# Graph-attention layers of a fused kernel: sums of squares on ScalarE, and other places for small steps in the engines' orders

## The diff under test

The weights' sums of squares (ten, for the bound) go from VectorE to ScalarE, with a semaphore of their own, and the context's squares from graphs 0 and 1 to graphs 1 and 2. VectorE takes the low half of a context group ahead of other work, in the first groups and in step 3, and makes the last weight halves and the constants later; TensorE waits for each weight chunk alone in its first step. The count, place and list matmuls stand at other points of the steps, and VectorE's list step behind a tile of the ending. GpSimd gathers context rows between the two halves of the indirect adds.

```diff
--- before.py
+++ after.py
@@ -224,10 +224,10 @@
                         ).then_inc(s.x_in[h], 16)
     s.sp_x = sp_x
 
-    def pool_x1(e, b):
+    def pool_x1(e, b, tiles=range(NT)):
 
         rows, first = rows_of(b)
-        for t in range(NT):
+        for t in tiles:
             if t % (NT // 2) == 0:
                 e.wait_ge(s.x_in[t // (NT // 2)], (b + 1) * 16)
             e.indirect_dma_start(out=s.x1[:, t], out_offset=None, in_=rows, element_offset=first,
@@ -903,6 +903,7 @@
         argmax_made, argmax_turned, argmax_ready, argmax_out = (
             sem("argmax_" + x) for x in ("made", "turned", "ready", "out"))
         verdict = kept.enter_context(nc.semaphore("verdict"))
+        weights_squared = sem("weights_squared")
         index_in, bound_made, bound_spread = sem("index_in", True), sem("bound_made"), sem("bound_spread_made")
 
 
@@ -994,8 +995,10 @@
             cols = slice(h * HALF, (h + 1) * HALF)
             e.matmul(z, b1_rows[:], b1s[:, cols], start=True, stop=False)
             for kk in range(KD):
-                if kk == KD // 2 and between:
-                    between(e)
+                if between:
+                    between(e, kk)
+                if n == 0:
+                    e.wait_ge(w1_lo, kk + 1)
                 for i, (w, x) in enumerate(PARTS):
                     ins = e.matmul(z, hT[w][:, u, kk, r * P:(r + 1) * P], w1s[x][:, kk, cols], start=False,
                                    stop=(kk == KD - 1 and i == 2))
@@ -1188,6 +1191,9 @@
                 e.indirect_dma_start(out=cx[:, r], out_offset=None, in_=a.ctx, element_offset=b * N * FI,
                                      in_offset=bass.IndirectOffsetOnAxis(ap=ctx_list[:, r:r + 1], axis=0)
                                      ).then_inc(cx_in, 16)
+
+        def pool_places(e, b):
+
             e.wait_ge(table_out, (b + 1) * 16)
             for t in range(NT):
                 e.indirect_dma_start(out=s.index[:, b, t:t + 1], out_offset=None, in_=place_dram[b],
@@ -1195,14 +1201,15 @@
                                      ).then_inc(slot_in, 16)
 
 
-        def dve_bound_weights(e, i):
+        def act_bound_weights(e, i):
 
             part = w0s[0][:, i] if i < KI else w1s[0][:, :, (i - KI) * FO:(i - KI + 1) * FO]
             part = part.bitcast(F32)
             junk = s.products if i < KI else s.products.rearrange("p (c o) -> p c o", c=KD)
             col = Q_W0 + i if i < KI else Q_W1 + i - KI
-            done(e.tensor_tensor_reduce(out=junk, in0=part, in1=part, scale=1.0, scalar=0.0, op0=ALU.mult,
-                                        op1=ALU.add, accum_out=bounds[:, col:col + 1]))
+            if i:
+                e.wait_ge(weights_squared, i)
+            e.activation(junk, part, ACT.Square, accum_out=bounds[:, col:col + 1]).then_inc(weights_squared, 1)
 
         def dve_bound_rest(e):
             done(e.tensor_tensor_reduce(out=q[:, 0:H], in0=b0[:], in1=b0[:], scale=1.0, scalar=0.0, op0=ALU.mult,
@@ -1213,6 +1220,7 @@
         def dve_bounds(e):
 
             e.wait_ge(att_in, 64)
+            e.wait_ge(weights_squared, KI + H)
             dve_bound_rest(e)
             dve_leads(e)
             e.wait_ge(cs_squared, B * NT // 2)
@@ -1322,8 +1330,8 @@
                         g, t0, n = LOADS_AT[b, S]
                         for t in range(t0, t0 + n):
                             sp_lead(e, g, t)
-                    if b < 2:
-                        sp_square(e, b * SLOTS + S)
+                    if b in (1, 2):
+                        sp_square(e, (b - 1) * SLOTS + S)
                     if S == 2:
                         if b + 1 < B:
                             sp_places(e, b + 1)
@@ -1373,17 +1381,23 @@
 
                 for par in y_out:
                     e.wait_ge(par, (b + 1) * (CT // 2 * 16))
-                s.pool_x1(e, b)
+                s.pool_x1(e, b, range(NT // 2))
+                if b + 2 < B:
+                    pool_rows(e, b + 2)
+                s.pool_x1(e, b, range(NT // 2, NT))
 
             k.pool(e)
             pool_twice(e, 0)
             pool_rows(e, 0)
+            pool_places(e, 0)
             pool_twice(e, 1)
             for b in range(B):
                 if b:
                     x1(b - 1)
+                if b == 0:
+                    pool_rows(e, 1)
                 if b + 1 < B:
-                    pool_rows(e, b + 1)
+                    pool_places(e, b + 1)
                 if b + 2 < B:
                     pool_twice(e, b + 2)
             e.wait_ge(h_lo, B * NQ * KD)
@@ -1447,31 +1461,38 @@
             dve_argmax(e, 1)
             w1_low(3)
             dve_argmax_rows(e, 1)
-            s.dve_consts(e)
-            for c in range(4, KD - 1):
-                w1_low(c)
+            w1_low(4)
             dve_turned(e, 0)
             for c in range(KD):
+                if c == KD - 1:
+                    dve_turned(e, 1)
                 dve_layer0(e, 0, c)
                 if c:
                     dve_low0(e, 0, c - 1)
-                if c == 2:
-                    w1_low(KD - 1)
+                if c == 3:
+                    w1_low(5)
             dve_low0(e, 0, KD - 1)
-            dve_turned(e, 1)
 
             def graph(b):
                 before, last = b - 1, b == B - 1
+                if b == 1:
+                    e.wait_ge(weights_squared, KI + H)
                 for S in range(SLOTS):
                     g, cs = chunks_of(b, S)
                     for c in cs:
                         dve_layer0(e, g, c)
+                        if b == 0 and S == 0 and c:
+                            w1_low(5 + c)
+                    if b == 0 and S == 2:
+                        s.dve_consts(e)
                     for c in cs[:-1]:
                         dve_low0(e, g, c)
                     if S == SLOTS - 1 and not last:
                         dve_turned(e, b * NQ + 3)
                     if S:
                         dve_layer1(e, b, S - 1)
+                    if S == GS - 1 and not last:
+                        dve_turned(e, b * NQ + 2)
                     for c in cs[-1:]:
                         dve_low0(e, g, c)
                     if S == 0 and b >= 2:
@@ -1486,18 +1507,21 @@
                         dve_lead(e, *lead)
                     if S == 0 and b + 1 < B:
                         dve_present(e, b + 1)
-                    if S == 1 and b + 1 < B:
+                    if S == 1 and not b:
                         dve_list(e, b + 1)
                         dve_place_rows(e, b + 1)
                     for lead in leads[1:]:
                         dve_lead(e, *lead)
-                    if (b, S) in ARGMAX_AT:
+                    if (b, S) in ARGMAX_AT and not b:
                         dve_argmax(e, ARGMAX_AT[b, S])
                     if b:
                         if 1 <= S < 5:
                             s.dve_tile(e, before, 2 * S - 2)
-                            if S == GS - 1 and not last:
-                                dve_turned(e, b * NQ + 2)
+                            if S == 1 and not last:
+                                dve_list(e, b + 1)
+                                dve_place_rows(e, b + 1)
+                            if (b, S) in ARGMAX_AT:
+                                dve_argmax(e, ARGMAX_AT[b, S])
                             s.dve_tile(e, before, 2 * S - 1)
                         if S == 2:
                             s.dve_norm(e, before, 0)
@@ -1510,14 +1534,8 @@
                         if S == 7 and last:
                             s.dve_chosen(e, before)
                             f.dve_tokens(e, before)
-                    else:
-                        for i in range(KI + H):
-                            if (2, 3, 3, 4, 4, 4, 4, 5, 6, 7)[i] == S:
-                                dve_bound_weights(e, i)
                     if (b, S - b) in ARGMAX_AT:
                         dve_argmax_rows(e, ARGMAX_AT[b, S - b])
-                    if S == GS - 1 and not last and not b:
-                        dve_turned(e, b * NQ + 2)
                     if S == SLOTS - 1:
                         if last:
                             f.dve_weights(e)
@@ -1579,11 +1597,12 @@
             act_turned(e, 0)
             e.wait_ge(b0_in, 16)
             for c in range(KD):
+                if c == KD - 1:
+                    act_turned(e, 1)
                 act_layer0(e, 0, c)
                 if c:
                     act_high0(e, 0, c - 1)
             act_high0(e, 0, KD - 1)
-            act_turned(e, 1)
 
             def squares_behind(b, S):
                 if (b, S) in LEADS_AT:
@@ -1613,8 +1632,12 @@
                         f.act_tokens(e, 0)
                         f.act_tokens(e, 1)
                     act_layer1(e, b, S)
-                    if 1 <= b * SLOTS + S <= B * NT // 2:
-                        act_square(e, b * SLOTS + S - 1)
+                    if not b:
+                        for i in range(KI + H):
```

(29 more changed lines are left out.)

## What the kernel has to compute

```python
def gat_layer(x, adj, W, a_self, a_neigh, b):        # H = 8 heads, F' = 128
    feat = jnp.einsum('nf,hfo->hno', x, W)
    e = leaky_relu(attn_self[:, :, None] + attn_neigh[:, None, :], 0.2)
    e = e + MASK_VAL * (1.0 - adj)[None, :, :]       # MASK_VAL = -1e10
    alpha = softmax(e, axis=-1)
    out = jnp.einsum('hnm,hmo->hno', alpha, feat) + b[:, None, :]
    return elu(transpose and reshape of out)         # [N, H * 128]

# x: [4, 1024, 1024], ctx: [4, 1024, 256]; adj is layernorm(x)
x = x + vmap(gat_layer_1(gat_layer_0(ctx, adj), adj))
# feed-forward on the 128 of 1024 tokens of each graph with the largest logit
logits = layernorm(x) @ Wr + br
weights, idx = top_k(logits, 128)
h = gelu(layernorm(x)[idx] @ W1 + b1)                # 1024 -> 4096
x = x.at[idx].add(softmax(weights) * (h @ W2 + b2))
```

## Baseline

| | before |
|---|---|
| median of 3 runs | 833.08 us (832.43 to 836.71) |
| profiled execution: its time | 827.65 us |
| profiled execution: its span | 825.8 us |
| TensorE (PE) busy | 668.0 us, 81% |
| VectorE (DVE) busy | 548.3 us, 66% |
| ScalarE (ACT) busy | 336.8 us, 41% |
| GpSimd (POOL) busy | 162.6 us, 20% |
| DMA | 143.38 MB, mean 174 GB/s |

### Profiler output for the unedited kernel

The page is one execution under the profiler, slowest core; times in us unless marked ns, Lnnn a source line. Parts: engine busy times, 40 slices in busy tenths (PEclk is TensorE's granted clock), DMA queues, the critical chain, the costliest instruction groups (busy, mean ns, idle before and its releaser), DMA issues.

```text
span 825.8 us, 9543 instructions
## 1 busy us (share of the span) xinstructions
PE 668.0 (81%) x3280; PEld 553.3 (67%) x3280; DVE 548.3 (66%) x1091; ACT 336.8 (41%) x566; POOL 162.6 (20%) x139
## 2 busy tenths in 40 slices
PE   0005778968997699969599697798989999999994
PEld 0004667746786578847598587686868888787994
DVE  8877797979976886787369846445452524345673
ACT  4535454554653264334344425161321505041561
POOL 0336132474605700611330000200000000001000
PEclk9999998979999899998799899899999999999998
DMA  8933077476289637989995606751331405052750
GB/s 269 313 131 115 30 243 264 166 158 162 102 288 262 151 128 282 250 234 369 372 232 198 230 1 210 274 154 52 102 102 49 135 23 175 25 158 98 229 180 29
DMA packets 94088, 143.38 MB, mean 174 GB/s; under 512 B 7634, under 2 KB 67154, under 8 KB 94036
## 3 DMA queue, kind: packets, MB, share of 16 engines
q1 hardware_dynamic: 84308, 115.44, 41.5%
q0 software_dynamic: 9728, 27.30, 14.4%
HBM read 115.42 MB, written 27.30 MB: 173 GB/s over the span
## 4 chain that ended last, share of the span: by engine, by line
PE 45%; DVE 27%; issue 12%; DMA 7%; ACT 4%; POOL 3%; SPq 0%; POOLq 0%; DVEq 0%; ACTq 0%
PE ps L746 17%; PE ps L728 15%; PE ps L1000 7%; DVE bn L245 3%; DVE ps L247 3%; PE ps L951 3%; DVE top_at L1039 3%; DVE top L1038 2%; DMA layer_rows<-y 2%; POOL x L233 2%; DVE diag L321 1%; DVE hT_lo L981 1%; ACT exp L964 1%; PE ps L300 1%; DMA fx<-layer_rows,token 1%
## 5 line engine op out<-in xcount | busy, mean ns | idle before, releaser
L746 PE MATMUL ps<-fxT_hi,fw_hi 128*128 128x512 f32 (+2 forms) x352 | 122.0, 347 | 3.5 <-DVE fxT_lo L570 2.5
L746 PE MATMUL ps<-fxT_hi,fw_lo 128*128 128x512 f32 (+2 forms) x352 | 121.4, 345 | 0.0
L746 PE MATMUL ps<-fxT_lo,fw_hi 128*128 128x512 f32 (+2 forms) x352 | 121.3, 345 | 0.0
L728 PE MATMUL ps<-fw_hi,hid_hi 128*128 128x512 f32 x256 | 105.1, 411 | 17.2 <-DVE fx L654 13.8
L1000 PE MATMUL ps<-w_hi,hT_hi 128*128 128x512 f32 x256 | 106.9, 417 | 0.0
L728 PE MATMUL ps<-fw_hi,hid_lo 128*128 128x512 f32 x256 | 103.6, 405 | 0.0
L728 PE MATMUL ps<-fw_lo,hid_hi 128*128 128x512 f32 x256 | 102.9, 402 | 0.0
L1000 PE MATMUL ps<-w_lo,hT_hi 128*128 128x512 f32 x256 | 102.8, 402 | 0.0
L1000 PE MATMUL ps<-w_hi,hT_lo 128*128 128x512 f32 x256 | 102.4, 400 | 0.0
L692 ACT ACTIVATE fw_hi<-fw 128x1024 fp32r<-128x1024 f32 x44 | 46.1, 1049 | 135.5 <-PE ps L728 135.5
L654 DVE TENSOR_TENSOR fx<-fx,ps 128x512 f32<-128x512 f32 x56 | 38.1, 686 | 79.5 <-PE ps L728 79.2
(11 more groups left out here) (225 smaller groups left out, 1297.6 us busy)
## 6 DMA issues: line engine op xcount, KB each, us to landing
fw<-in_L_ffn_W_dram SPq DMA_DIRECT2D x88, 512.0 KB, 4.6
xa<-in_x_dram SPq DMA_DIRECT2D x32, 512.0 KB, 4.8
x<-in_x_dram SPq DMA_DIRECT2D x8, 2048.0 KB, 11.7
out_dram<-x SPq DMA_DIRECT2D x32, 512.0 KB, 5.3
layer_rows<-y SPq DMA_DIRECT2D x16, 512.0 KB, 4.5
x<-in_L_xattn_W_dram SPq DMA_DIRECT2D x8, 512.0 KB, 7.3
cs<-in_ctx_dram SPq DMA_DIRECT2D x16, 256.0 KB, 3.6
y<-in_L_xattn_W_dram SPq DMA_DIRECT2D x2, 512.0 KB, 7.7
```

The source lines that it names most:

```text
L728: ins = e.matmul(ps[:, 2 + r % 2], hids[w][:, j, b * P:(b + 1) * P], w2s[x][:, j, h * HALF:(h + 1) * HALF], start=(j == 0 and n == 0), sto ...
L746: ins = e.matmul(ps[:, j % 2, at], w1s[w][:, j % 2, kk], fxT[x][:, kk, at], start=(kk == 0 and i == 0), stop=(kk == KD - 1 and i == 2))
```

## On the chip

The kernel now needs 1.5% less time.

The changed kernel takes 821.92 us (819.69 to 825.18), the kernel before beside it 834.85 us (832.43 to 836.71): a ratio of 0.985, 95% interval 0.980 to 0.990. It is 12.9 us faster. In three later batches the kernel before had medians of 831.93 to 833.06 us, and against those the gain is 10 to 11 us.

The account below looks back on a forecast made before the run. TensorE was taken to set the pace of the four graphs until about 400 us, waiting mostly on VectorE. Terms summed to 26 us gained, of which about 18 us was kept, giving 815 us, range 805 to 828.

Parts of the forecast that it names:

- count, place and list steps: TensorE's wait of 5.7 us for upper loses about 2.8 us; its waits for listed_rows, 5.5 us, lose 4 us.
- The start: First low half no longer behind constants and three weight halves, about 3.5 us; second group's turn behind last chunk, 1 us.
- The gather between the indirect adds: Graph 2: gathering context rows after four indirect adds, not eight, removes the 6.2 us wait for them; 5.5 us gained.
- The low halves: Context groups' cxT_lo waits of 6.3 and 3.7 us: both halves move ahead of VectorE's other work; 7 us gained.
- The squares of the weights off VectorE: Ten sums of squares, about 1.37 us each, leave VectorE in graph 0: 2 us besides the low-half wait; ScalarE has room.
- What comes back: Other waits, from VectorE's load in graph 1 and context squares between SyncE's stores, leave about 18 of 26 us.
- The rival: Graphs 1 and 2: list waits make tiles and ranks late, last graph no earlier, about 838 us; no chance of its own.

## Looking back

### Why the prediction was right, and where its sum was not

Predicted were 815 us, with a range of 805 to 828; measured were 821.9, from 834.9. The direction and the reason, TensorE waiting for small steps of other engines, were right. The gain was sized at 18 us and came to 12.9. Below, the lead is how much earlier a kernel's layer-1 result comes than that of the kernel before, and a wait is named by the tile that TensorE waits for: `cxT_lo` is the low half of a context group, `upper` belongs to the count, `listed_rows` to the list, `exp` to layer 0's activation, `y` to the result of layer 1. The steps one by one:

**The main cause is the place of the count, place and list steps.** With these alone put back, the changed kernel took 833.35 us against 832.77 for the kernel before it, a ratio of 1.001 (0.997 to 1.005): nothing of the gain was left. That is 11.4 us above the 821.9 of the change. The prediction gave them 2.8 us for the count (from the wait of 5.7 us for upper) and 4 us for the list, 6.8 us together. The waits themselves were read about right: that of 5.7 us became 2.7, and the 5.5 us for listed_rows went. The effect on the kernel is what was undersized. With the steps back its last layer-1 result came 11.8 us later than in the changed kernel: the first one came 3.3 us later, and between the two TensorE stood idle 43.9 us instead of 38.2 and was busy 2.8 us longer, at a granted clock of 0.92 instead of 0.94. By name, the waits for upper, listed_rows and exp grew by 13.0 us (exp from 9.5 to 13.4), and those for y and cxT_lo shrank by 8.1. The 3.3 us at the start come from the place of the count in the first step. Its matmuls start at 89.1 us with the steps back and at 89.4 in the changed kernel, and there TensorE waits 3.6 and 3.3 us for upper. In the middle of the step it has twelve of the step's matmuls still to do behind the count, at the new place three, so the lead at the first layer-1 result was 0.6 us and not 3.9. The time of the count is not set by the weight halves that VectorE now makes in that step. VectorE waits for GpSimd's indirect loads (`twice`), with the count, place and list steps back:

```profile
87.22 0.17 DVE L1100 TENSOR_SCALAR bits<-twice 128x8 uint32<-128x8 uint32 x1 [1.09 <-DMA twice<-argmax]
```

So the 11.4 us are what these steps are worth beside the other moves. On the kernel before, all small steps moved (these, the low half of step 3 and VectorE's argmax) gave 6.1 us, 826.70 against 832.77; the count, place and list steps alone were not moved there.

**The start** (constants and weight halves out of the way of the first low half, and the second group's turn behind the last chunk) was put at 4.5 us, and the lead at the first layer-1 result is 3.9. What it is worth at the end is open, since no run moved it alone. The changed kernel with only the old gather has the new start, the small steps and the squares moved, and took 828.07 us against 833.06; the kernel before with the small steps alone took 826.70 against 832.77. Beside the old gather, start and squares together gave nothing that can be told.

**The gather between the indirect adds** was put at 5.5 us, from the wait of 6.2 us for gathered rows. Put back in the changed kernel it cost 6.2 us (828.07 against 821.92), so the size was near. But by itself it was worth nothing: in the kernel before, the moved gather took the wait away and the time was 830.88 us, ratio 0.999, because the low half of the context group, behind a tile of the ending, ended last instead (3.7 us in that stretch), and the wait for y grew from 1.9 to 3.9 us. And the small steps moved without it gave 826.70 us, with a wait of 9.5 us for the rows. The prediction added the two as if each were free of the other. How they depend on each other is seen on one side: with the small steps moved, all waits for gathered rows came to 15.4 us, where the kernel before had 6.2, since the list comes later there, and the moved gather takes them to 0.5. The other side is not shown: the wait for a low half that appeared in graph 2 of the kernel before, 3.7 us, is still 3.0 in the changed kernel. No run had these two moves and nothing else.

**The low halves** were put at 7 us. With that of step 3 back the time was 825.87 us, 4.0 us more, which is not clear of the noise (ratios 0.990, 0.987 to 0.993, and 0.985, 0.980 to 0.990). With the count, place and list steps back in both, it was: 839.71 us with the low half (and VectorE's argmax step) back too, 833.35 without. The step that failed was to take it that the full waits of 6.3 and 3.7 us, less a little, would be gained. The wait for cxT_lo fell from 18.4 to 8.8 us, but most of that is the start. From 62 to 90 us, before and after:

```profile
PE ps L951 <- DVE cxT_lo L929: 8.4, 2, 5.4
PE ps L952 <- DVE cxT_lo L930: 1.5, 1, 1.5
```

and from 110 to 290 us before, after, and in the changed kernel with the low half of step 3 back:

```profile
PE ps L951 <- DVE cxT_lo L929: 10.0, 2, 6.3
PE ps L952 <- DVE cxT_lo L930: 7.3, 4, 3.0
PE ps L952 <- DVE cxT_lo L930: 16.0, 3, 6.0
```

The wait of 6.3 us in graph 0 became 1.2. That of 3.7 us in graph 1 is still 2.9: the low half stands ahead of the tile now, but VectorE comes to it only at 193.2 us, without a pause, from the statistics of the ending and the result of the step before. And graph 2 has one of 3.0 us where the kernel before waited for gathered rows.

**The squares of the weights off VectorE** were put at 2 us besides. They give nothing that can be told: back on VectorE, 822.67 us. And by themselves they make the kernel slower, 836.35 us against 833.06, ratio 1.004 (1.002 to 1.006). "ScalarE has room" was true of its busy share and wrong of its place: it stands between TensorE's layer 0 and VectorE, and a square of 1.02 us (below, with its 0.19 us for the sum) ahead of relu and exp can become a wait of TensorE. The wait for exp was 7.1 us with only the squares moved, against 4.1 before, and in the changed kernel it was 9.5 with the squares on ScalarE and 6.2 with them on VectorE. One line of operation and duration, of the changed kernel, as min, median and max in ns:

```profile
L1212 ACT ACTIVATE ps<-w_hi x10: 1020/1022/1031, 91.2 to 149.8; 128x1024 f32<-128x1024 f32 x10
```

**What comes back** was the weakest step. The prediction kept 18 of 26 us, and named VectorE's load in graph 1 and context squares between SyncE's stores. Nearly twice its allowance of 8 us came back: TensorE's waits of 60 to 400 us lost 23.1 us under the names that it listed and gained 14.2 us under y and exp. The largest piece is in graph 3. VectorE's waits from 318 to 400 us, of the changed kernel:

```profile
DVE bn L245 <- DMA x<-layer_rows,index: 7.2, 2, 6.2
```

The kernel before waited 0.4 us there. Its last layer-1 result of graph 2 came at 320.0 us and the first indirect add went out at 328.9; in the changed kernel it was 307.7 and 321.9, so 12.3 us of lead became 7.0. The context's squares are the main cause of that. SyncE issues in order: its load of the next context piece goes out at 309.01 us, when ScalarE has squared the piece before, and two stores that stood behind that load go out just ahead of the row store (309.44 to 310.81 us). The row store landed in 10.40 us; in the kernel before it took 6.74. With the squares back in graphs 0 and 1 the store landed in 6.52 us, and the lead no longer fell in graph 3 (8.5 us at the end of graph 2, 9.4 at the end of graph 3). That kernel paid for the squares in earlier graphs, though, and took 819.78 us, which is not clearly less than 821.92. So the context squares between SyncE's stores were foreseen, and their effect is shown; as a whole, where the squares stand is worth about nothing.

By the Trainium skill, "DMA: Bandwidth & Descriptors", section "Issuing engines are not separate DMA queues", transfers that different engines start run on the same 16 DMA engines and interleave. The trace agrees as far as sharing goes: the same row store took 10.40 us with two stores just ahead, and 6.52 us without them. All three are SyncE's, so for transfers of different engines no run here shows it.

**The rival**, that tiles and ranks would come late because VectorE waits at the list for TensorE and the second half of the adds waits for that list, and give about 838 us, did not come. VectorE takes its tile first, and from 150 to 330 us it had no wait for the list's matmuls that the profile shows. Something of it can be seen: in graph 2 VectorE waited 4.6 us for the first tile's rows with a finished result of TensorE behind it, and TensorE 4.0 us for that result (y).

**The clock has a part that no term held.** Timed executions of the kernel before had a mean granted clock of 0.939 to 0.950, those of the changed kernel 0.950 to 0.956. At the same 0.950 the kernel before took 827.65 (its profiled execution), 828.6 and 829.8 us, and the changed one 821.0. By that some 7 to 9 us are waits, and the rest of the 12.9, some 4 to 6 us, would go with a slightly higher clock. This is a rough estimate from four executions of three batches, and no run shows that fewer gaps are what raised the clock. By the Trainium skill, "TensorE: Matmul & The Clock Gate", Part 1, "the default state is throttled, and activity releases the throttle". The trace agrees in the stretch below. In the kernel before, the wait of 6.3 us for cxT_lo ends in the stretch from 120 to 130 us (columns: busy us and instructions of TensorE's matmuls, its weight loads, VectorE, ScalarE and GpSimd, then granted clock, DMA share, GB/s):

```profile
120.00:130.00 10.00, 4.28 (x21) 4.19 (x22) 6.41 (x10) 2.91 (x9) 7.42 (x7) 0.66 0.98 364
```

TensorE is busy 4.28 of 10 us, and the granted clock is 0.66, that is, partly the lower level of 1.2 GHz and partly 2.4 GHz.

### What to carry to other kernels

A small step on a busy engine costs by its place, not by its length: ask of each which wait it ends and what stands behind that wait. Don't add up waits that lie in a row as if they were independent, since taking one away uncovers the next; the moves here were worth nothing measurable (gather), 6 us (small steps) and -3 us (weights' squares) one at a time on the kernel before, and 12.9 us all together, with the new start, which was not run alone. And look where a wait that shrank stood: a total over the whole stretch can hide that the fall belongs to another move. And before work is given to the engine with the lowest busy share, see whether that engine stands in the path between the busy ones.

### What the runs showed of the hardware that was not expected

The same instructions in the same order can differ by 1.6 us within one step. The kernel before and the same kernel with only GpSimd's gather of context rows moved between the indirect adds have the same program on TensorE and VectorE in graph 0; from its first result to its second they took 11.7 and 13.3 us. The stretch from 100 to 110 us of the kernel before, and then of the other, with the columns as in the row above from 120 to 130 us:

```profile
100.00:110.00 10.00, 7.80 (x48) 6.21 (x47) 9.46 (x27) 4.91 (x14) 3.19 (x4) 1.00 0.50 159
```

```profile
100.00:110.00 10.00, 7.80 (x40) 6.00 (x40) 8.57 (x23) 3.48 (x9) 2.84 (x3) 0.83 0.39 134
```

TensorE is busy 7.80 us in both, but with 48 matmuls at a granted clock of 1.00 in the one and 40 at 0.83 in the other. A lead of that size at one step of one trace is therefore no evidence; the medians and the change of the lead across several graphs are.

How long a load of 256 KB takes depends on what stands ahead of it. The changed kernel's context pieces landed in 3.1 us at the median and 15.4 us at most, the latter right behind a load of 2,048 KB; ScalarE stood 7.1 us for it in graph 2.
